# A drain of the PE in place of semaphores on matmuls in the gather passes of a graph network

**Profiler page.** The page is one execution under the profiler, slowest core; times in us unless marked ns, Lnnn a source line. Parts: engine busy times, 40 slices in busy tenths (PEclk is TensorE's granted clock), DMA queues, the critical chain, the costliest instruction groups (busy, mean ns, idle before and its releaser), DMA issues. The chain is left out here.

```text
span 8248.5 us, 129336 instructions
## 1 busy us (share of the span) xinstructions
PE 6109.6 (74%) x27369; PEld 4642.7 (56%) x27370; DVE 4159.4 (50%) x9347; ACT 1889.1 (23%) x5309; POOL 5270.2 (64%) x5246
## 2 busy tenths in 40 slices
PE   3789779978978977886775456688567767776775
PEld 2568667757856766773554345566444544454453
DVE  6566556656655655662235344577832242234224
ACT  4333333333333333334442100012110000000000
POOL 1777677677767767757774577400257757775776
PEclk9899889989989988998897655599878997897788
DMA  5444444444444444433330466433133323332332
GB/s 161 137 134 134 130 131 134 130 131 133 139 124 131 134 124 132 132 115 109 102 102 22 158 212 213 160 132 113 58 92 103 102 85 103 102 100 82 103 102 87
DMA packets 423906, 995.27 MB, mean 121 GB/s; under 512 B 124608, under 2 KB 190016, under 8 KB 407360
## 3 DMA queue, kind: packets, MB, share of 16 engines
q0 software_dynamic: 246800, 677.71, 28.3%
q1 hardware_dynamic: 152608, 293.79, 10.8%
q10 hardware_dynamic: 24336, 22.16, 0.8%
HBM read 858.93 MB, written 134.35 MB: 120 GB/s over the span
## 5 line engine op out<-in xcount | busy, mean ns | idle before, releaser
L283 POOL DMA_INDIRECT ring<-node_table,idx x4608 | 4550.6, 988 | 1719.5 <-issue 1692.8
L321 PE MATMUL psAT<-ring,S 128*128 128x256 f32 x6080 | 1923.6, 460 | 707.9 <-DVE AGG L365 263.9
L250 DVE SCALAR_TENSOR_TENSOR S<-iota,block_start,dst_f 128x512 f32<-128x512 f32 x1900 | 1421.7, 748 | 1449.9 <-PE psAT L321 1087.1
L497 PE MATMUL psAT<-ring,S 128*128 128x256 f32 x7600 | 1941.1, 413 | 152.0 <-DVE AGG L614 122.8
L321 PEld LDWEIGHTS psAT<-ring,S 128*128 128x128 f32 x6080 | 1252.4, 223 | 1373.6 <-issue 659.9
L497 PEld LDWEIGHTS psAT<-ring,S 128*128 128x128 f32 x7600 | 1529.4, 206 | 508.0 <-DVE S L250 197.3
L656 DVE TENSOR_TENSOR ring<-ring,psE 128x256 f32<-128x256 f32 x2560 | 938.4, 415 | 737.9 <-DMA ring<-node_table,idx 523.1
L566 ACT ACTIVATE ring<-ring 128x256 f32<-128x256 f32 x2560 | 905.9, 409 | 1006.2 <-DVE ring L656 1002.8
L283 POOL DMA_INDIRECT ring<-att_table,idx x512 | 504.2, 985 | 245.9 <-issue 245.3
L438 PE MATMUL psE<-we_stk,stk 128*128 128x256 bf16 x2560 | 391.4, 281 | 349.3 <-DVE ring L656 337.1
L365 DVE TENSOR_TENSOR AGG<-AGG,psAT 128x256 f32 x384 | 161.8, 421 | 828.8 <-PE psAT L321 828.8
(11 more groups left out here) (304 smaller groups left out, 4767.2 us busy)
## 6 DMA issues: line engine op xcount, KB each, us to landing
stk<-stack_table SPq DMA_DIRECT2D x320, 256.0 KB, 2.9
ring<-node_table,idx POOLq DMA_INDIRECT x4608, 2.8
rows_table<-ring SPq DMA_DIRECT2D x64, 1072.0 KB, 4.7
ring<-rows_table SPq DMA_DIRECT2D x64, 1072.0 KB, 4.9
node_table<-tab ACTq DMA_DIRECT2D x136, 128.0 KB
stack_table<-stk SPq DMA_DIRECT2D x64, 256.0 KB, 2.0
node_table<-tab SPq DMA_DIRECT2D x96, 128.0 KB, 1.7
ring<-att_table,idx POOLq DMA_INDIRECT x512, 2.8
```

The lines of the kernel that those rows point to most:

```text
L250: nc.vector.scalar_tensor_tensor(S[:, 4 * g:4 * g + 4, :], iota[:, :].unsqueeze(1).to_broadcast([P, 4, P]), block_start[:, bass.ds(blk, 1) ...
L283: nc.gpsimd.indirect_dma_start(ring[:, q, 0:gw], None, table, bass.IndirectOffsetOnAxis(ap=idx[:, q:q + 1], axis=0)).then_inc(gathered[q], 16)
L321: ins = nc.tensor.matmul(psA[:, 0:D], S[:, u, :], ring[:, q, 0:D], start=(u == 0), stop=(u == U - 1))
L497: ins = nc.tensor.matmul(psA[:, 0:D], S[:, u, :], ring[:, U * ob + u, 0:D], start=(u == 0), stop=(u == U - 1))
```

**Timings so far.**

| what | before |
|---|---|
| time, median of 3 runs | 8254.16 us (8248.55 to 8258.25) |
| the profiled execution: its own time, its span | 8250.65 us, 8248.5 us |
| PE busy | 6109.6 us (74%) |
| weight loads (PEld) busy | 4642.7 us (56%) |
| VectorE (DVE) busy | 4159.4 us (50%) |
| GpSimd (POOL) busy | 5270.2 us (64%) |
| mean granted PE clock | 0.851 |
| unit matmuls, message passes (L497) | 1941.1 us busy, 7600 instructions |
| unit matmuls, edge passes (L321) | 1923.6 us busy, 6080 instructions |
| gathers from the node table (L283) | 4550.6 us busy, 4608 issues |

**Task.**

```python
edge_index = jnp.stack([src, dst])            # dst sorted, dst = 4096 * uniform ** 2
# layer 0, five times
h_in = h + vn[batch]
emsg = jax.nn.relu(h_in[src] + edge_attr @ We[l] + be[l])
agg = jax.ops.segment_sum(emsg, dst, num_segments=N)
t = jax.nn.relu((h_in + agg) @ W1[l] + b1[l]) @ W2[l] + b2[l]
...
# layer 1: one sum of x[src] * edge_weight
agg = jax.ops.segment_sum(x[src] * edge_weight[:, None], dst, num_segments=N)
# layer 2: attention, with a segment_max over the edges' scores and a weighted sum
amax = jax.ops.segment_max(alpha, dst, num_segments=n)
...
# layer 3: three plain sums, h = segment_sum((h @ W)[src] * norm, dst) + b
x = _layernorm(x + layer(x))                  # behind each layer
```

**Patch.** No matmul in these passes carries a semaphore increment any more. The PE is drained and the drain signals instead: for the whole unit of S (8 at once, not 4 and 4), for an encoded octet, for the transposes, the hidden products and the virtual node's steps. In a message pass the second unit of an octet signals its S behind the drain of `turn`, `octet_free` is signalled behind the encode's drain and no longer on its first matmul, and `f_result` behind `hid`.

```diff
 # edge_pass, unit (max_pass in the same way)
-    ins = nc.tensor.matmul(psA[:, 0:D], S[:, u, :], ring[:, q, 0:D],
-                           start=(u == 0), stop=(u == U - 1))
-    if u % 4 == 3:
-        ins.then_inc(onehot_used, 4)
+    nc.tensor.matmul(psA[:, 0:D], S[:, u, :], ring[:, q, 0:D],
+                     start=(u == 0), stop=(u == U - 1))
+pe.drain().then_inc(onehot_used, U)
 pe.reg_add(npe, npe, U)
 units(pe, None, cnt, unit)
-pe.drain().then_inc(octet_free, 1)
+pe.sem_inc(octet_free, 1)
 # message_pass, encode
-    if u == 0 and frees:
-        ins.then_inc(octet_free, 1)
-ins.then_inc(encoded, U)
+pe.drain().then_inc(encoded, U)
+if frees:
+    pe.sem_inc(octet_free, 1)
 # message_pass, turn, hid, result
-ins.then_inc(f_turned, 1)
+pe.drain().then_inc(f_turned, 1)
-ins.then_inc(f_hid, 1)
+pe.drain().then_inc(f_hid, 1)
+pe.sem_inc(f_result, 1)
-if half == 1:
-    ins.then_inc(f_result, 1)
 # message_pass, units of an octet
-        if u % 4 == 3:
-            ins.then_inc(onehot_used, 4)
 unit(True)
+pe.drain().then_inc(onehot_used, U)
 with pe.If(cnt > 1):
     with pe.Fori(1, cnt):
         n = pe.snap(nf_pe)
         result(n, 0)
         unit(False)
         turn(n)
+        pe.sem_inc(onehot_used, U)
         result(n, 1)
         hid(n)
 # max_pass, transposes (the virtual node's steps and the second layer's root products in the same way)
-nc.tensor.transpose(psE[:, 512:512 + P], d16[:, :], ident[:, :]).then_inc(scoresT, 1)
+nc.tensor.transpose(psE[:, 512:512 + P], d16[:, :], ident[:, :])
+pe.drain().then_inc(scoresT, 1)
```

More of the change, by code:

```diff
@@ L437, in encode @@
                                 pe.wait_ge(pre_added, U * o + u + 2)
-                            ins = nc.tensor.matmul(psE[:, D * u:D * u + D], stk[:, ob, P * u:P * u + P],
-                                                   we_stk[:, :], start=True, stop=True)
-                            if u == 0 and frees:
-                                ins.then_inc(octet_free, 1)
-                        ins.then_inc(encoded, U)
+                            nc.tensor.matmul(psE[:, D * u:D * u + D], stk[:, ob, P * u:P * u + P],
+                                             we_stk[:, :], start=True, stop=True)
+                        pe.drain().then_inc(encoded, U)
+                        if frees:
+                            pe.sem_inc(octet_free, 1)
                     def turn(n):
@@ L449, in turn @@
                         for f in range(2):
-                            ins = nc.tensor.transpose(psT[:, P * f:P * f + P], tin[:, 0, P * f:P * f + P],
-                                                      ident[:, :])
-                        ins.then_inc(f_turned, 1)
+                            nc.tensor.transpose(psT[:, P * f:P * f + P], tin[:, 0, P * f:P * f + P], ident[:, :])
+                        pe.drain().then_inc(f_turned, 1)
                     def hid(n):
@@ L459, in hid @@
                             for f in range(2):
-                                ins = nc.tensor.matmul(psO[:, P * j:P * j + P], w1_sb[:, f, P * j:P * j + P],
-                                                       tT[:, 0, P * f:P * f + P], start=(f == 0), stop=(f == 1))
-                        ins.then_inc(f_hid, 1)
+                                nc.tensor.matmul(psO[:, P * j:P * j + P], w1_sb[:, f, P * j:P * j + P],
+                                                 tT[:, 0, P * f:P * f + P], start=(f == 0), stop=(f == 1))
+                        pe.drain().then_inc(f_hid, 1)
+                        pe.sem_inc(f_result, 1)
                     def result(n, half):
@@ L470, in result @@
                                 pe.wait_ge(f_relu, n + n + half - 1)
-                            ins = nc.tensor.matmul(psV[:, 0:D], hT[:, 0, P * j:P * j + P], w2[:, j, :],
-                                                   start=(j == 0), stop=(j == 3))
-                        if half == 1:
-                            ins.then_inc(f_result, 1)
+                            nc.tensor.matmul(psV[:, 0:D], hT[:, 0, P * j:P * j + P], w2[:, j, :],
+                                             start=(j == 0), stop=(j == 3))
                     encode(0, 0, False)
@@ L496, in unit @@
                                         pe.wait_ge(onehot_ready, c + u + 4)
-                                    ins = nc.tensor.matmul(psA[:, 0:D], S[:, u, :], ring[:, U * ob + u, 0:D],
-                                                           start=(u == 0), stop=(u == U - 1))
-                                    if u % 4 == 3:
-                                        ins.then_inc(onehot_used, 4)
+                                    nc.tensor.matmul(psA[:, 0:D], S[:, u, :], ring[:, U * ob + u, 0:D],
+                                                     start=(u == 0), stop=(u == U - 1))
                                 pe.reg_add(npe, npe, U)
                             unit(True)
+                            pe.drain().then_inc(onehot_used, U)
                             with pe.If(cnt > 1):
@@ L523, in _ @@
                     pe.drain()
-                    for s in (f_turned, f_turned, f_hid, f_hid, f_result):
+                    for s in (f_turned, f_turned, f_hid, f_hid, f_result, f_result):
                         pe.sem_inc(s, 1)
@@ L733, in _ @@
                             nc.tensor.transpose(psE[:, 0:P], gs[:, P * g:P * g + P], ident[:, :])
-                            nc.tensor.transpose(psE[:, 512:512 + P], d16[:, :], ident[:, :]).then_inc(scoresT, 1)
+                            nc.tensor.transpose(psE[:, 512:512 + P], d16[:, :], ident[:, :])
+                            pe.drain().then_inc(scoresT, 1)
                             pe.wait_ge(runs_ready, n + 1)
                             nc.tensor.transpose(psE[:, 1024:1024 + P], run[:, :], ident[:, :])
-                            nc.tensor.transpose(psE[:, 1536:1536 + P], last[:, :], ident[:, :]).then_inc(runsT, 1)
+                            nc.tensor.transpose(psE[:, 1536:1536 + P], last[:, :], ident[:, :])
+                            pe.drain().then_inc(runsT, 1)
                             pe.wait_ge(picks_ready, n + 1)
@@ L749, in unit @@
                                             pe.wait_ge(onehot_ready, c + u + 4)
[L750 to L754, removed]
+                                        nc.tensor.matmul(psA[:, (HEADS + 1) * u:(HEADS + 1) * (u + 1)],
+                                                         S[:, u, :], picks[:, U * half + u, :],
+                                                         start=True, stop=True)
+                                    pe.drain().then_inc(onehot_used, U)
                                     pe.reg_add(npe, npe, U)
@@ L1636, in first_pe @@
                     for b in range(NB):
-                        ins = nc.tensor.matmul(psV[:, 0:D], ones[:, :], now[:, D * b:D * b + D],
-                                               start=(b == 0), stop=(b == NB - 1))
-                    ins.then_inc(vn_pe, 1)
+                        nc.tensor.matmul(psV[:, 0:D], ones[:, :], now[:, D * b:D * b + D],
+                                         start=(b == 0), stop=(b == NB - 1))
+                    pe.drain().then_inc(vn_pe, 1)
                     for n, w in enumerate((wa_sb, wb_sb)):
@@ L1642, in first_pe @@
                         for f in range(2):
-                            ins = nc.tensor.transpose(psT[:, P * f:P * f + P], vtin[:, P * f:P * f + P], ident[:, :])
-                        ins.then_inc(vn_pe, 1)
+                            nc.tensor.transpose(psT[:, P * f:P * f + P], vtin[:, P * f:P * f + P], ident[:, :])
+                        pe.drain().then_inc(vn_pe, 1)
                         if n == 0:
@@ L1648, in first_pe @@
                         for f in range(2):
-                            ins = nc.tensor.matmul(psO[:, 0:D], vtT[:, P * f:P * f + P], w[:, f, :],
-                                                   start=(f == 0), stop=(f == 1))
-                        ins.then_inc(vn_pe, 1)
+                            nc.tensor.matmul(psO[:, 0:D], vtT[:, P * f:P * f + P], w[:, f, :],
+                                             start=(f == 0), stop=(f == 1))
+                        pe.drain().then_inc(vn_pe, 1)
                 pe.wait_ge(we_split, l + 1)
@@ L1851, in turn_weights @@
                     for g in range(2):
-                        ins = nc.tensor.transpose(turned_weight(s_, f)[:, P * g:P * g + P],
-                                                  w1_sb[:, g, D * s_ + P * f:D * s_ + P * f + P], ident[:, :])
-            ins.then_inc(weights_turned, 1)
+                        nc.tensor.transpose(turned_weight(s_, f)[:, P * g:P * g + P],
+                                            w1_sb[:, g, D * s_ + P * f:D * s_ + P * f + P], ident[:, :])
+            pe.drain().then_inc(weights_turned, 1)
         def copy_weights(dve):
@@ L1878, in root_pe @@
                     for f in range(2):
```

(12 more changed lines are left out.)

**Estimate beforehand.** Gathers were taken to bound a message pass early and the PE late. Losses of 165 us in five message passes, 60 us in four edge passes and 45 us in the max pass sum to 270 us: 8525 us, between 8370 and 8690 us.

**Effect.** The kernel now needs 8.1% more time.

The kernel became slower: 8929.19 us (median of 8 runs, 8881.83 to 8934.44) against 8258.06 us before (median of 8 runs), a ratio of 1.0807 with a 95% interval of 1.079 to 1.0824. That is 671 us more; 270 us were forecast, in a range that ended at 8690 us.

A forecast was written before the change was run, and what follows sets the result against it.

The forecast's parts named there:

- the PE is the limit late in a message pass and the gathers early in it: Message pass: GpSimd gathers set the pace early, 1.25 us each; late, the PE is busy 69.2 to 73.6 of 75 us.
- a drain costs 0.4 us each: Late two-unit octets of a message pass: a weight load waits for each of four drains, 0.4 us each, drain included.
- the prediction had for the whole change there, 33 us: Message passes: some 24 late octets lose about 1.8 us each, 43 us, less about 10: 33 us a pass, 165 in five.
- the 10 us a pass that idle PE time was to take back: Late half of a message pass: idle PE time absorbs about 10 of the 43 us added.
- S, signalled whole, leaves 0.2 us open behind the perceptron products: Message pass, between units: the first half of S is rebuilt behind the unit, mostly covered by perceptron products; 0.2 us remain.
- the edge passes lose 60 us: Edge passes: unit gap grows from 0.71 to about 1.6 us, the ring absorbs most; 15 us a pass, 60 in four.
- the max pass, a chain between VectorE and the PE, loses 45 us: Max pass: 95 units in a chain, half of them exposed to about 0.9 us, 45 us.
- The way to the other side: Message passes: gathers cover late octets, 0.1 us returned per matmul signal, some 50 us gained, near 8200 us; chance of faster 0.05.

**Why the prediction was right on the direction and wrong on the size.**

The main cause: with a drain the PE's sequencer no longer runs ahead of the matmuls. Its register loads, additions, branches and waits behind the drain, which used to pass under the matmuls, then stand in the open: the load of an octet's block count and its register work ran under the encode's matmuls before, and fill 0.7 us of the gap behind the encode's drain after. In a late two-unit octet of a message pass the steps behind the four drains came later by 0.71, 0.40, 0.82 and 1.29 us. With the drains alone, and every signal still on its matmul, the kernel took 8636.49 us against 8263.72 us. Moving that register load of the changed kernel ahead of the drain cut the gap behind it from 1.35 to 0.69 us and gave back 261 us of the 671 us; 163 us of them are a shorter busy time of the units' matmuls, with a granted clock of 0.95 to 1.00 in late windows against 0.91.

The points of the prediction, one by one:

- That the PE is the limit late in a message pass and the gathers early in it: right. Early on, 59 gathers were issued in 75 us after and 60 before; late, the PE did 278 instructions in 75 us where it had done 380. The first half of a pass grew by only 7 to 11 us.
- That a drain costs 0.4 us each: the step that failed. It was read from the weight load that starts 0.38 us before the last matmul ends, and left out what the sequencer does next. Four drains were priced at 1.6 us an octet and cost 3.2 us. The cheapest gap measured was 0.11 us, where the next matmuls follow at once, 0.28 us later than without a drain; the dearest was 1.39 us, where the load of the block count and the register work and waits of the next unit follow.
- That the clock stays: never said, and missing from the sum. With the four gaps, the granted clock in late windows fell from 1.00 to 0.91, and the first unit took 5.40 us, not 3.72 us, in 14 or 15 of the 24 two-unit octets in the late half of a pass and in 7 or 8 of the 8 others there. The units of the five passes took 158 us longer than with the drains alone, 32 us a pass, nearly as much as the prediction had for the whole change there, 33 us. With 3.2 us of gaps in each of the 24 octets, 77 us, that is 109 us a pass; the passes grew by 123.5 us. The rest lies outside these gaps, in good part in the first half of a pass. So the 10 us a pass that idle PE time was to take back do not show. How far the gaps must grow for the clock to fall was not tried; with the drains alone the late windows stayed at 0.98 to 1.00.
- That S, signalled whole, leaves 0.2 us open behind the perceptron products: wrong both ways and small. Without drains the second unit waits 0.51 us, and the kernel with late signals alone took 8310.34 us against 8263.72 us; with drains the wait vanishes behind the first drain.
- That the edge passes lose 60 us: too high. The gap between their units grew nearly as forecast, from 0.71 to 1.40 us (1.6 us forecast), but the ring of four octets took nearly all of it. The three plain passes grew by 8, 1 and 9 us, the weighted one by 7 us.
- That the max pass, a chain between VectorE and the PE, loses 45 us: right in size. From the first to the last of its 32 copies of scores it took 643.3 us before and 685.2 us after, 42 us more. Its 95 units waited 126.4 us for the adds of the units ahead before and 188.1 us after; how much of the 42 us the drains of its transposes make was not tried.
- The way to the other side, that signals on matmuls cost time that a drain would give back: not seen. A first unit of 16 instructions at full clock takes 3.72 us with two signals on it and 3.72 us with none; a second one, behind a drain, takes 3.62 us with them and 3.62 us without.

The Trainium skill's page "TensorE: Matmul & The Clock Gate" says, under "Step-by-step: what each phase is for", that the sequencer pops the next instruction as soon as one is committed and does not wait for the array to empty. The trace agrees: before, no group of the late two-unit octet shown starts more than 0.03 us behind the end of the one ahead; with drains, up to 1.3 us. The Trainium skill's same page says under "The cost: per-tile semaphore tail" that the increments serialize when the matmul of every tile increments a semaphore. Here two on a unit's 16 instructions cost nothing measurable, 3.72 us either way; no run here has one on every matmul.

**What to carry to other kernels.**

Where an engine's sequencer runs ahead, a drain costs above all the work behind it: here 0.28 us where matmuls followed at once and up to 1.3 us where a register load followed. Before putting one in, list the register loads, branches and waits that come next, and move them ahead of it. If one signal is enough, leave it on the last matmul, where it was free here. When a change opens gaps on a PE that was busy all the time, price the clock as well: look for rows of the same matmuls at the lower clock in the same trace.

**What the runs showed of the hardware.**

- The gap behind a drain of the PE ranged from 0.11 us to 1.39 us by what followed it; one register load from SBUF (298 ns) and the register work that goes with it were worth 0.66 us of it. The drain behind the encode ended within 0.03 us of the last matmul's end.
- Gaps that differ little can cost very differently through the clock: with 0.52, 0.11, 0.74 and 1.19 us in an octet the late windows were granted 0.98 to 1.00, with 0.55, 0.23, 0.65 and 1.32 us they were granted 0.91. No gap among them reached 1.4 us, and yet the clock fell to 1.2 GHz within most late octets. Which of the gaps tips it stays open.
